# Two stricter waits on TensorE: unit 3 of the first FFN and unit 6 of the second wait for the product of the unit ahead

### What is the reference?

```python
x = _layernorm(x + _L0_attn_ref(x, Wq, Wkv, Wo))        # 32 query heads, 8 key heads, rotary, causal
x = _layernorm(x + _L0_ffn_ref(x, ...))                 # Hadamard mixes around a gated FFN, INTER = 1024
x = _layernorm(x + _L1_attn_ref(x, w_attn, w_proj))     # 16 heads of 16, causal
x = _layernorm(x + _L1_ffn_ref(x, ...))                 # 8 experts of 128, top 2, and a shared FFN of 512
```

```python
x_up = x @ W_up.T * (Wscale_ug[:INTER] * SCALE)
x_gate = x @ W_gate.T * (Wscale_ug[INTER:] * SCALE)
x = jax.nn.silu(x_gate) * x_up
...
gu = jnp.einsum('th,ehf->etf', x, w_gate_up)
act = _silu_and_mul(gu)
eo = jnp.einsum('eti,eih->eth', act, w_down)
routed = jnp.einsum('te,eth->th', combine, eo)
shared = _silu_and_mul(x @ w_sh_gate_up) @ w_sh_down
```

### What was edited?

In the first FFN `hide(3)` waits for 3 products (units 0 to 2) and no longer for 2. In the second FFN, after `hide(5)` and `descend(0)`, TensorE waits for 6 products (units 0 to 5) before `hide(6)`. No instruction of any other engine differs.

```diff
@@ first_ffn, tensor @@
                 def hide(u, lo=0, hi=T, parts=slice(0, 2)):
 
                     pe.wait_ge(ff_rounded, KC * hi // HALF)
-                    after(pe, product_ready, u - 1)
+                    after(pe, product_ready, u if u == 3 else u - 1)
@@ second_ffn, tensor @@
                     if u >= LAG:
                         descend(u - LAG)
+                    if u == LAG:
+                        pe.wait_ge(product_ready, u + 1)
                 for step in range(UNITS1 - LAG, E + 1):
                     descend(step)
```

### Where does the old version spend its time?

How to read it: one execution, slowest core, us unless ns; L and a number is a source line. 1 busy time by engine, 2 the same in 40 slices (tenths; PEclk the granted TensorE clock), 3 DMA queues, 4 the chain that set the end, 5 groups by cost and what they waited for, 6 DMA issues and landing times.

```text
span 335.1 us, 7118 instructions; the slowest of 8 cores (331.5 to 335.1 us)
## 1 busy us (share of the span) xinstructions
PE 324.1 (97%) x2262; PEld 267.7 (80%) x2265; DVE 244.4 (73%) x770; ACT 220.4 (66%) x570; POOL 193.8 (58%) x186
## 2 busy tenths in 40 slices
PE   7999999999999999999999999999999999999993
PEld 2768697897896987987978776888998777759992
DVE  2789888898888888888988538554276877545974
ACT  3468998978879779788789714744336888603320
POOL 0636078369779678788654721187757984302331
PEclk9999999999999999999999999988889999999987
DMA  7379321302211112012012114004352221000000
GB/s 191 106 208 312 112 68 33 115 5 80 65 35 34 33 35 68 1 35 65 6 33 65 35 33 157 1 2 126 101 168 63 65 72 55 4 0 2 2 0 31
DMA packets 11188, 21.98 MB, mean 66 GB/s; under 512 B 4112, under 2 KB 4752, under 8 KB 10768
## 3 DMA queue, kind: packets, MB, share of 16 engines
q1 hardware_dynamic: 11152, 21.53, 21.8%
HBM read 21.00 MB, written 0.52 MB: 64 GB/s over the span
## 4 chain that ended last, share of the span: by engine, by line
PE 84%; DVE 5%; issue 3%; ACT 2%; POOL 2%; DMA 2%; POOLq 0%; DVEq 0%; SPq 0%; ACTq 0%
PE bank L460 11%; PE bank L427 11%; PE bank L382 9%; PE bank L443 9%; PE bank L1206 6%; PE bank L469 5%; PE bank L1789 5%; PE bank L1230 4%; PE bank L1469 4%; PE bank L1482 3%; PE bank L408 3%; PE bank L136 2%; PE bank L1116 2%; PE bank L1504 2%; DMA a_o_t<-in_x_cols 2%
## 5 line engine op out<-in xcount | busy, mean ns | idle before, releaser
L629 ACT ACTIVATE a_probs<-bank,a_nmax 128x256 f32<-128x256 f32 (+3 forms) x128 | 67.0, 530 | 13.9 <-DVE a_nmax L763 12.8
L763 DVE CUSTOM_DVE_ANT_0 bank<-bank,mask_rows 128x256 f32<-128x256 f32 (+3 forms) x128 | 60.7, 506 | 5.4 <-PE bank L427 5.0
L427 PE MATMUL bank<-a_k_t,a_q_t 128*128 128x256 f32 (+2 forms) x256 | 60.5, 345 | 0.7 <-ACT a_probs L629 0.7
L930 POOL TENSOR_TENSOR a_qk<-a_q_cos,a_q_sin 128x320 f32<-128x320 f32 (+2 forms) x36 | 28.7, 797 | 43.1 <-DVE a_q_sin L738 43.1
L443 PE MATMUL bank<-ident,a_probs 128*128 128x128 f32 x320 | 47.2, 274 | 0.4 <-ACT a_probs L629 0.3
L443 PEld LDWEIGHTS bank<-ident,a_probs 128*128 128x128 f32 x320 | 37.5, 140 | 5.4 <-ACT a_probs L629 2.1
L637 ACT COPY a_probs_t<-bank 128x512 f32<-128x512 f32 x64 | 36.8, 589 | 7.2 <-PE bank L443 6.6
L427 PEld LDWEIGHTS bank<-a_k_t,a_q_t 128*128 128x128 f32 x256 | 38.3, 189 | 3.7 <-issue 3.0
L382 PE MATMUL bank<-a_w_qkv,x_t 128*128 128x384 f32 x192 | 39.3, 342 | 1.0 <-ACT x_t L667 1.0
L460 PE MATMUL bank<-a_probs_t,a_v 128*64 128x512 f32 (+3 forms) x256 | 38.0, 439 | 0.0
L382 PEld LDWEIGHTS bank<-a_w_qkv,x_t 128*128 128x128 f32 x192 | 32.5, 188 | 2.3 <-issue 1.5
(11 more groups left out here) (180 smaller groups left out, 697.6 us busy)
## 6 DMA issues: line engine op xcount, KB each, us to landing
a_spread<-a_by_row SPq DMA_DIRECT2D x32, 128.0 KB, 2.9
a_w_raw<-in_w_qkv SPq DMA_DIRECT2D x8, 384.0 KB, 3.9
w_raw<-in_w_experts SPq DMA_DIRECT2D x5, 512.0 KB, 3.5
a_ug_raw<-in_w_ug SPq DMA_DIRECT2D x8, 256.0 KB, 4.1
a_w_out<-in_w_o SPq DMA_DIRECT2D x1, 2048.0 KB, 13.5
raw_room<-in_w_experts SPq DMA_DIRECT2D x4, 512.0 KB, 4.2
down<-in_w_dp SPq DMA_DIRECT2D x1, 1024.0 KB, 6.7
raw_room<-in_w_qk SPq DMA_DIRECT2D x1, 1024.0 KB, 5.1
```

The lines of the kernel that those rows point to most:

```text
L427: mm = pe.matmul(s_bank[c][:, col:col + wide], q_t[:, h, t * P:(t + 1) * P], k_t[m][:, 0:wide], start=(m == 0 and (t, col) == tiles[0]), s ...
L629: e = act.activation(probs[:, h % 2, PROB_AT[t]:PROB_AT[t] + w], s_bank[c][:, col:col + w], ACT.Exp, bias=nmax[:, h % 2, t:t + 1], scale=- ...
L763: m = dve.tensor_tensor_reduce(at, at, mask_rows[:, T - (t + 1) * P:], -1.0, -MASKED, ALU.add, ALU.min, nmax[:, h % 2, t:t + 1])
L930: return pool.tensor_tensor(qk[:, t, lo:hi, :].rearrange("p h d -> p (h d)"), q_cos[:, ring, at], q_sin[:, ring, at], ALU.add)
```

### What were the times without the change?

| | |
|---|---|
| time, median of 3 | 334.52 us |
| the profiled execution | 336.91 us |
| its span, slowest core (4) | 335.1 us |
| spans of cores 0 to 7 | 331.5, 331.7, 332.8, 333.1, 335.1, 335.0, 333.9, 333.8 us |
| mean granted TensorE clock, cores 0 to 7 | 0.998, 0.997, 0.988, 0.989, 0.971, 0.972, 0.981, 0.978 |
| busy on core 4: PE, DVE, ACT, POOL | 97%, 73%, 66%, 58% |
| granted clock, 220 to 250 us | core 4: 0.81; core 0: 1.00 |
| granted clock, 315 to 325 us | core 4: 0.81; core 0: 1.00 |
| PE L1206 (first FFN, gate and up), core 4 | x120, 24.9 us busy, first at 206.3, last at 232.3 us |
| PE L1789 (second FFN, gate and up), core 4 | x144, first at 300.48, last at 324.1 us |
| the same line on core 0 | first at 298.19 us, span 331.5 us |

### Faster or slower?

Run time went up by 2.0%.

The changed kernel takes 341.73 us (median of 4 runs, 340.65 to 341.94), the kernel before, timed beside it, 334.42 us. Slower by 7.3 us, outside the range of the forecast (333.9 to 337.6 us). The ratio of the runs is 1.0205, 95% interval 1.0191 to 1.022, which is 6.4 to 7.4 us of 334.42.

A forecast was written before the change was run, and what follows sets the result against it. The prediction took TensorE to set the pace in both FFNs, losing only clock. Pauses costing 3.5 us, less 3.1 us of clock kept, plus 0.5 us for a later drop, gave 335.4 us, range 333.9 to 337.6 us.

The forecast's parts named there:

- The new wait of unit 3: First FFN: TensorE waits about 2.0 us for the product of unit 2.
- that of unit 6: Second FFN: TensorE waits 2.3 us for the product of unit 5.
- the first wait would swallow a later one: First FFN: unit 7's 0.72 us wait for a product behind GpSimd vanishes, leaving 1.3 us net.
- The second wait: Second FFN, ahead of unit 6: nearly all of the pause reaches the end, cost 2.2 us.
- 3.1 us could be won back: Both FFN stretches: pauses may prevent the drops to 0.81, gaining 1.8 us in the first and 1.3 us in the second.
- the 0.5 us added for a later drop: After the first pause TensorE runs some 27 us without a gap, so the drop may come later: 0.5 us, slowest core.
- a case in which the pauses bring nothing: Both places: the clock falls on some core as before and the cost is paid for nothing, 338 to 339 us.

The follow-up runs named there:

- the first pause alone: Only the stricter wait of unit 3 in the first FFN, added to the kernel before: 336.41 us against 333.91, ratio 1.0072.
- the second alone: Only the stricter wait ahead of unit 6 in the second FFN, added to the kernel before: 337.40 us against 333.91, ratio 1.0102.
- the early rounding: Kernel before plus only the first FFN's new wait, with ScalarE rounding unit 2 ahead of unit 3's tanh: 336.06 us against 333.91, ratio 1.0061.

### Why was the prediction wrong?

The main cause of the +7.3 us is that both new waits hold TensorE on a path where nothing takes the time back. With TensorE busy on zeros during both waits, so that no clock fell on any core, the kernel was still 4.4 us slower than the one before (338.32 against 333.91 us). The rest is mostly the clock: left idle in the waits, TensorE drops to a granted 0.50 behind them on some of the cores, and the slowest core sets the time. The same kernel with idle waits took 340.55 us in the same kind of comparison: 2.2 us more.

The forecast was +0.9 us: 3.5 us for the two waits, less 3.1 us for a clock that the pauses might keep up, plus 0.5 us should it fall later. Step by step:

- The new wait of unit 3 in the first FFN was forecast at 2.0 us, that of unit 6 in the second at 2.3 us; they measured 1.94 and 2.23 us. Right.
- That the first wait would swallow a later one, the 0.72 us that unit 7 waits for a product held up behind GpSimd, so that 1.3 us net remain: this step failed. It held GpSimd's chain fixed while TensorE paused. But ScalarE works in order and rounds unit 2 behind the tanh of unit 3, and that tanh waits for the paused matmuls. On a core with a full clock, ScalarE stood idle for 2.72 us, GpSimd's long subtraction came later with it, and unit 7 still waited 0.74 us. The first wait alone costs such a core 2.2 to 2.3 us. With the rounding of unit 2 put ahead of that tanh, the wait of unit 7 was gone and the first wait cost such a core 1.3 us, the forecast figure; the time of the slowest core changed much less (336.06 against 336.41 us), because it is one at 0.50.
- The second wait was put at 2.2 us net; 2.5 us were measured between two cores at full clock. Nearly right: nothing behind it took the time back.
- That 3.1 us could be won back failed, and weighs most against the forecast. These 3.1 us were the time that the slowest core lost in two stretches at a granted 0.81. They were read from one profiled execution, which took 336.91 us where the timed ones took 334.5. Both numbers were known beforehand, and their difference of 2.4 us said that the timed executions ran under other conditions. Profiled again, the kernel before took 333.98 us, with 1.00 on all cores in both stretches, and in 24 executions no core's mean clock was under 0.994. Nearly nothing could be won back. Nor did the pause guard against the drop: in the changed kernel cores 2 and 3 still read 0.81 from about 235.5 to 241.5 us. On core 3 this cost 0.7 us against core 7, which had the same fall to 0.50 behind the first pause (82.7 against 82.0 us from the end of that pause to the first expert unit); the 0.5 us added for a later drop were of the right size there.
- The clock's fall to 0.50 behind a pause was not in the sum at all. In it the 12 matmuls of unit 6 take up to 2.93 us and not 1.68. Idle waits against filled ones: 2.2 us on the slowest core.

Summed again from what was measured: 2.2 us for the first wait, 2.5 us for the second, 2.2 us for the clock and nothing won back are 6.9 us, between the two comparisons of the whole change (6.6 and 7.3 us). The prediction had a case in which the pauses bring nothing, 338 to 339 us; it was too low because it, too, had the first wait at 1.3 us and no fall to 0.50.

On the clock, the Trainium skill bears on the 0.50 and on the 0.81. The section "What's actually happening" of its page "TensorE: Matmul & The Clock Gate" says that idleness takes the array to 4/8 of its clock and that activity releases it again; the 0.50 behind the pauses, and its absence when they were filled, agree. In the section "Why this matters for your kernels" the same page of the Trainium skill warns of longer idle gaps than these; here a pause of 1.94 us was already enough on some cores, and the measurement decides. In the section "Seeing it yourself" the same page of the Trainium skill describes a limiter that takes a whole die to 13/16 of the clock. The value agrees with the 0.81; the extent does not, since in the first profiled execution of the kernel before cores 2 and 3 read 0.81 in the second FFN while cores 0 and 1 of the same die read 1.00.

Open: why the drop to 0.81 is in one execution of the kernel before and not in another, and what part of the 0.7 us between the two comparisons of the whole change is chance. Their intervals overlap (6.4 to 7.4 us and 5.7 to 7.4 us), but the changed kernel's cores also ran at lower mean clocks in the first (down to 0.976) than in the second (0.986 at the least). Whether those timed executions had more stretches at 0.50 or at 0.81 is not on record.

### What carries over to other kernels?

A stricter wait on the engine that sets the pace costs its whole length, and it moves every engine that works in order behind that one; before a later wait is counted as absorbed, follow who feeds it and whether that chain starts behind the new pause. If a pause on TensorE can't be avoided, fill it with matmuls on zeros into a free bank: here that gave back 2.2 of 6.6 us. And before a slow stretch of a profile is priced as a gain, compare the profiled execution's time with the timed ones: what makes only the profiled one slow can't be won (here 336.91 against 334.5 us).

### What did the runs show of the hardware that was not expected?

- Pauses of TensorE of 1.94 and 2.23 us, between stretches in which it was fully busy, were followed by some 3.4 us at a granted 0.50 in 20 of 56 cases, a case being one pause on one core (seven in the first profile of the changed kernel, three in the second, four with the first pause alone, two with the second alone, four with the early rounding). In the same places pauses filled with matmuls on zeros had none in 16 cases. Which core is hit changes from execution to execution.
- The fall can come when TensorE is already at work again: on core 3 of the changed kernel the window from 218 to 220 us, in which the first pause ends (218.86 us), still reads 1.00, the next one 0.50.
- The drop to 0.81, on six cores of the first profile of the kernel before in stretches of 10 to 31 us, was on none in the second, with the same program. In 24 executions of it the cores' mean clocks were 0.994 to 1.000.
